# First layer of two feed-forward stages as three products of float16 halves, the low half made by GpSimd

## The chip, the core and the metric

The program runs on one core of one Trainium2 chip. The metric is the device time of one execution, in microseconds (us); less is better. The engines have one queue each: PE (TensorE, whose weight loads are listed apart as PEld), DVE (VectorE), ACT (ScalarE), POOL (GpSimd) and SP (SyncE, which here only issues DMAs). An engine takes its own instructions strictly in order and waits on semaphores for the others.

## The reference

Input `x` is 16 x 256 tokens of 128 features. Six stages add to it; the fourth and part of the fifth matter here. `_mha` is run twice, `a1` (self-attention) and `a2` (cross-attention), and each ends in a feed-forward part:

```python
x_out = x + o @ li1_w + li1_b
h = jax.nn.gelu(_ln(x_out, ln3_g, ln3_b) @ li2_w + li2_b, approximate=False)
return x_out + h @ li3_w + li3_b          # li2_w is 128 x 512, li3_w is 512 x 128
```

After the second of them comes a mixture of eight experts (softmax gate, each token to its best expert, at most 640 tokens for each), whose routing needs the finished tokens.

## The kernel before

All 4096 tokens stay in SBUF as 32 tiles of 128. The two feed-forward parts are two calls of `mha_ffn`, with the tags `bf` (after self-attention, the second feed-forward of the whole program) and `cf` (after cross-attention, the third). Each call walks over `NB` = 8 groups of 4 tiles, one group in one step `n`, and a step has 4 slots. In slot `m` of step `n` PE makes hidden block `m` of group `n`, called product (n, m) below: 128 x 512 weights-by-tokens, one bank of PSUM. ACT applies Gelu to each block (`scalar_hidden`, L1309). In slot 1 PE transposes the normalised tokens of group n+1 (L1220), and ACT applies gain and offset and writes them as `zT` (L1321) for the next step. In slots 2 and 3 PE makes the closing products of group n-1 (L1234, eight fp32 products a slot, each recorded as two MATMUL rows; so are the 512-column products of L1198). DVE adds bias and residual (L1246, L1252), computes the statistics of group n+2 (L151, L155, L160), GpSimd raises them to -1/2 (`gpsimd_rstd`, L171), and DVE normalises (L188).

`zT` has two buffers. In this program memory of an earlier stage is used again, so that `zT` of the even groups carries the name `b_w_wv` in the profile, and the two buffers of `z` the names `b_w_wq` and `b_w_wk`. Likewise `f_h_wl` is at times the scaled attention output. Digits at the end of names are left out in the profile.

Each engine's program is written out in order; no scheduler moves anything. Around the eight steps lie the last slots of the stage before (`last_slot`, `before....`) and the first slots of the stage after (`next_slot`, `after....`). What matters of that:

- On GpSimd, step 0 of `bf` holds `after.gpsimd_split(i)` for i = 0, 1, 2: it waits for all weights of the cross-attention stage (`c_w_...`, loaded by SP) and then splits three of them into float16 halves (L1950, L1952). They stand ahead of the slots of step 0.
- In `cf`, steps from 3 on also hold the routing of group n-3: PE transposes the tokens (L2486, in slot 3 of the step before), ACT copies them (L2522), PE makes the gate logits in slot 0 (L2494, L2497), DVE takes maximum, index and counts (`vector_first`, L2445 to L2457), PE makes the places in slot 2 (L2509, L2512), DVE the row numbers, and GpSimd sends the rows by four indirect DMAs (L2412). `vector_first` stands on DVE's queue behind the closing addition (L1246, L2430) and the statistics of the newest finished group.

The f16-halves form is already used elsewhere: the first feed-forward stage makes each product of 128 x 512 as three (L951, L952, L953), with the low half made by DVE.

## Time and profile before

| | us |
|---|---|
| device time, median of 3 runs | 1406.42 |
| lowest and highest of them | 1405.67, 1414.69 |
| span of the profiled execution, first to last instruction | 1400.8 |
| PE busy | 1315.5 |
| DVE busy | 980.5 |
| ACT busy | 853.3 |
| POOL busy | 665.9 |

The profiled execution's own device time is not listed apart; its span is 5.6 us under the median of the runs and 4.9 us under the lowest, and what lies around the span is not touched by the kernel's text. A busy PE is not a PE at its peak: matmuls overlap and their ends are modelled, so that a pitch between two starts is a better duration than a row's own length. The stage `bf` runs from about 942 to 1014 us of the span, `cf` from about 1205 to 1292 us.

### The profile page before, as it was taken

The page shows a single profiled execution, that of the slowest core. Times are in us where ns is not written, and L with a number is a line of the kernel's source. Part 1 is how long each engine was busy: PE and PEld are TensorE (multiplying, and loading weights), DVE is VectorE, ACT ScalarE, POOL GpSimd, SP SyncE. Part 2 cuts the span into 40 slices and gives each one's busy share as a digit, 9 for nine tenths or more (in the row PEclk, how much of TensorE's full clock was granted, in tenths as well). Part 3 has the DMA queues.
Part 4 walks back from the last instruction along what each step waited for, and adds up shares of the span by engine and source line. Part 5 has one row for each costly group of instructions (what it writes and reads, how often), then busy time and mean ns, then how long its engine had stood idle before and what let it go on. Part 6 is the DMA issues. An engine that isn't in the chain of part 4 may idle for free.

```text
span 1400.8 us, 44205 instructions
## 1 busy us (share of the span) xinstructions
PE 1315.5 (94%) x18555; PEld 862.1 (62%) x18558; DVE 980.5 (70%) x2242; ACT 853.3 (61%) x1349; POOL 665.9 (48%) x1134
## 2 busy tenths in 40 slices
PE   6999999988999998989999999998989999999995
PEld 4455555554555554456777777666767777677585
DVE  7788888875555554668888888664568887876243
ACT  3678777876665665567777777653466666532352
POOL 4465666542000002246666666453347776455265
PEclk8899999998999999999999999999999999999898
DMA  7000000000600000000110000011001111022461
GB/s 229 3 4 3 4 3 2 4 3 2 173 0 1 1 1 1 1 3 18 33 33 18 33 33 18 33 48 46 1 33 48 44 51 49 32 94 85 134 172 44
DMA packets 54742, 53.85 MB, mean 38 GB/s; under 512 B 8857, under 2 KB 48797, under 8 KB 54290
## 3 DMA queue, kind: packets, MB, share of 16 engines
q1 hardware_dynamic: 50642, 44.20, 10.2%
q0 software_dynamic: 2816, 6.11, 1.2%
q8 instruction: 148, 2.42, 0.7%
q10 hardware_dynamic: 1088, 0.72, 0.2%
q14 instruction: 48, 0.39, 0.1%
HBM read 20.34 MB, written 14.49 MB: 25 GB/s over the span
## 4 chain that ended last, share of the span: by engine, by line
PE 73%; DVE 12%; POOL 6%; ACT 3%; issue 3%; DMA 1%; SPq 1%; POOLq 0%; DVEq 0%; ACTq 0%
PE psum L1572 6%; DVE a_nm L623 4%; PE psum L1600 4%; PE psum L1234 4%; PE psum L960 4%; PE psum L961 4%; PE psum L962 4%; PE psum L1198 3%; PE psum L2623 3%; PE psum L535 2%; PE psum L1543 2%; PE psum L381 2%; PE psum L1584 2%; DVE c_nm L2113 2%; PE psum L2598 1%
## 5 line engine op out<-in xcount | busy, mean ns | idle before, releaser
L1655 DVE TENSOR_REDUCE b_nm<-psum 128x4 f16<-128x1024 f32 x128 | 156.5, 1223 | 52.3 <-PE psum L1577 51.6
L740 ACT ACTIVATE a_prob<-psum 128x768 f32<-128x768 f32 (+1 forms) x160 | 136.1, 853 | 51.1 <-PE psum L467 49.4
L792 POOL TENSOR_SCALAR_AFFINE_SELECT a_prob<-a_prob 128x512 f32<-128x512 f32 x128 | 84.2, 658 | 109.1 <-ACT a_prob L740 109.0
L623 DVE TENSOR_REDUCE a_nm<-psum 128x4 f16<-128x1024 f32 (+1 forms) x96 | 117.1, 1221 | 25.9 <-PE psum L480 24.7
L171 POOL TENSOR_TENSOR f_ln_rstd<-f_ln_tmp,pow_half 128x4 f32<-128x4 f32 x24 | 26.3, 1097 | 200.6 <-DVE f_ln_tmp L160 200.5
L1088 ACT ACTIVATE xo_sb<-psum,f_w_h_s 128x512 f32<-128x512 f32 x64 | 44.0, 688 | 88.3 <-PE psum L962 88.3
L1572 PE MATMUL psum<-b_QTh,b_KTh 32*128 32x256 f16 x512 | 70.4, 272 | 7.3 <-DVE b_nm L1655 5.2
L1577 PE MATMUL psum<-b_KTh,b_QTh 32*128 32x256 f16 x512 | 70.6, 273 | 0.0
L1572 PE MATMUL psum<-b_QTh,b_KTl 32*128 32x256 f16 x512 | 69.3, 268 | 0.0
L1572 PE MATMUL psum<-b_QTl,b_KTh 32*128 32x256 f16 x512 | 69.3, 268 | 0.0
L1577 PE MATMUL psum<-b_KTl,b_QTh 32*128 32x256 f16 x512 | 69.3, 268 | 0.0
L1577 PE MATMUL psum<-b_KTh,b_QTl 32*128 32x256 f16 x512 | 69.3, 268 | 0.0
L2741 POOL DMA_INDIRECT out_dram<-m_ys,m_number x40 | 42.1, 1053 | 42.7 <-DVE m_ys L2666 33.2
L1741 ACT ACTIVATE f_hT0h<-psum 128x1024 f32<-128x1024 f32 x32 | 32.7, 1023 | 45.2 <-PE psum L1584 45.2
L1029 DVE TENSOR_TENSOR f_hT1l<-xo_sb,f_hT1h 128x512 f16<-128x512 f32 x32 | 22.1, 692 | 47.7 <-ACT f_hT1h L1089 47.7
L1778 POOL TENSOR_SCALAR_AFFINE_SELECT b_late<-f_hT0h 128x256 f32<-128x256 f32 x64 | 36.9, 599 | 37.2 <-ACT f_hT0h L1741 37.2
L1029 DVE TENSOR_TENSOR f_hlastl<-xo_sb,f_hlasth 128x512 f16<-128x512 f32 x32 | 22.1, 692 | 46.2 <-ACT f_hlasth L1089 46.2
L960 PE MATMUL psum<-f_hT0h,f_h_wh 128*128 128x512 f16 x128 | 49.3, 385 | 5.3 <-DVE f_hT0l L1023 5.2
L618 DVE TENSOR_REDUCE a_nm<-psum 128x8 f16<-128x512 f32 x64 | 41.0, 683 | 13.1 <-PE psum L519 13.1
L961 PE MATMUL psum<-f_hT0l,f_h_wh 128*128 128x512 f16 x128 | 49.3, 385 | 0.0
L962 PE MATMUL psum<-f_hT0h,f_h_wl 128*128 128x512 f16 x128 | 49.2, 384 | 0.0
L1584 PE MATMUL psum<-b_nmT,b_group_row 32*128 32x256 f16 x512 | 48.9, 268 | 0.0
(457 smaller groups left out, 4644.0 us busy)
## 6 DMA issues: line engine op xcount, KB each, us to landing
f_h_wh<-b_rden SPq DMA_DIRECT2D x64, 128.0 KB, 2.1
f_h_wh<-c_rden SPq DMA_DIRECT2D x64, 128.0 KB, 2.1
expert_in<-empty SPq DMA_DIRECT2D x8, 662.5 KB, 10.2
m_xt<-expert_in SPq DMA_DIRECT2D x7, 662.5 KB, 5.8
m_w<-in_L_ffn_w_dram SPq DMA_DIRECT2D x16, 256.0 KB, 2.5
x_sb<-in_x_dram SPq DMA_DIRECT2D x8, 256.0 KB, 4.3
f_w_h_w<-in_L_ffn_h_w_dram SPq DMA_DIRECT2D x2, 1024.0 KB, 7.7
out_dram<-m_send SPq DMA_DIRECT2D x8, 256.0 KB, 2.4
```

The costliest lines, as they stand in the source:

```text
L623: nc.vector.tensor_reduce(out, psum[:, banks, :].rearrange("p i (a b) -> p i a b", a=groups), X, ALU.max, negate=True).then_inc(max_done, 1)
L740: nc.scalar.activation(prob[unit % 5][:, :, 0:width], psum[:, first:first + 2, 0:width], ACT.Exp, scale=SCALE).then_inc(exp_done, 1)
L792: nc.gpsimd.affine_select(out=diagonal, in_=diagonal, compare_op=ALU.is_ge, fill=0.0, base=0, pattern=[[0, 4], [1, P]], channel_multiplier ...
L960: nc.tensor.matmul(bank, wh[:, k, m * P:m * P + P], xh[:, k, :], start=(k == 0), stop=False)
L961: nc.tensor.matmul(bank, wh[:, k, m * P:m * P + P], xl[:, k, :], start=False, stop=False)
L962: inst = nc.tensor.matmul(bank, wl[:, k, m * P:m * P + P], xh[:, k, :], start=False, stop=(k == K4 - 1))
L1234: inst = nc.tensor.matmul(bank[:, to], hT[n % 2][:, k, to], li3[:, k, :], start=(t == 0 and k == 0), stop=True, skip_group_check=True)
L1572: t.matmul(psum[:, first_bank + i, to], key[r, g, own], q[r, g, :], start=(k + first + second == 0), stop=False, skip_group_check=True)
L1577: inst = t.matmul(psum[:, 2 + i, to], q[r, g, own], key[r, g, :], start=(k + first + second == 0), stop=(first == 1), skip_group_check=True)
L1584: inst = t.matmul(psum[:, first_bank + i, k * T:k * T + T], self.group_row[r, g, :], self.nmT[n % 2][r, :], start=False, stop=True, skip_g ...
L1600: inst = t.matmul(self.pr.psum[D * j:D * j + D, 6, 0:T], self.group_col[:, g, :], self.prob[(unit + j // 2) % 4][:, j % 2, kb * T:kb * T + ...
L1655: v.tensor_reduce(self.nm[:, :, :].rearrange("p t (j r) -> p j t r", r=32)[:, 2 * e:2 * e + 2, :, g], self.pr.psum[:, 2:4, :].rearrange("p ...
```

## The change

Product (n, m) in fp32 becomes three products in float16 that add up in one bank: high weights by high tokens, low weights by high tokens, high weights by low tokens. The high half is the value rounded to float16, the low half what is left. The weights are split once for each call: the high half by ACT (`li2h`), the low half by GpSimd (`li2l`). The tokens are split in every step: ACT writes the high half from PSUM (`zTh`), then once more the fp32 value (`zT`, now one buffer), and GpSimd subtracts (`gpsimd_low`, `zTl`). The third product of slot 0 waits for it. The closing products stay fp32.

```diff
@@ mha_ffn_weights
+    w.halves = [pr.sb(f"{tag}_li2{x}", [P, HID], F16, mem) for x in "hl"]
@@ mha_ffn
-    zT = [tiles[2], pr.sb(tag + "_zT1", [P, N4], F32, mem)]
+    zT = tiles[2]
+    zTh, zTl = ([pr.sb(f"{tag}_zT{x}{i}", [P, N4], F16, mem) for i in range(2)] for x in "hl")
+    li2h, li2l = w.halves
@@ tensor_program
                     if slot == 0:
-                        nc.tensor.wait_ge(zT_ready, n + 1)
+                        nc.tensor.wait_ge(zT_high, n + 1)
+                    if u == 0:
+                        nc.tensor.wait_ge(li2_low, 1)
                     if u >= 3:
                         nc.tensor.wait_ge(act_done, u - 2)
-                    nc.tensor.matmul(psum[:, u % 3, :], li2[:, slot * P:slot * P + P], zT[n % 2][:, :], start=True,
-                                     stop=True).then_inc(full, 1)
+                    bank, cols = psum[:, u % 3, :], slice(slot * P, slot * P + P)
+                    nc.tensor.matmul(bank, li2h[:, cols], zTh[n % 2][:, :], start=True, stop=False)
+                    nc.tensor.matmul(bank, li2l[:, cols], zTh[n % 2][:, :], start=False, stop=False)
+                    if slot == 0:
+                        nc.tensor.wait_ge(zT_low, n + 1)
+                    nc.tensor.matmul(bank, li2h[:, cols], zTl[n % 2][:, :], start=False, stop=True).then_inc(full, 1)
@@ scalar_program
+        nc.scalar.activation(li2h[:, :], li2[:, :], ACT.Copy).then_inc(li2_high, 1)
...
-                    nc.scalar.activation(zT[(n + 1) % 2][:, :], psum[:, 3, :], ACT.Identity, bias=w["cols"][:, 1, :],
+                    nc.scalar.activation(zTh[(n + 1) % 2][:, :], psum[:, 3, :], ACT.Identity, bias=w["cols"][:, 1, :],
+                                         scale=w["cols"][:, 0, :]).then_inc(zT_high, 1)
+                    if n >= 0:
+                        nc.scalar.wait_ge(zT_low, n + 1)
+                    nc.scalar.activation(zT[:, :], psum[:, 3, :], ACT.Identity, bias=w["cols"][:, 1, :],
                                          scale=w["cols"][:, 0, :]).then_inc(zT_ready, 1)
@@ gpsimd_program
+    def gpsimd_low(n):
+        nc.gpsimd.wait_ge(zT_ready, n + 1)
+        nc.gpsimd.tensor_tensor(zTl[n % 2][:, :], zT[:, :], zTh[n % 2][:, :], ALU.subtract).then_inc(zT_low, 1)
+
     def gpsimd_program():
         for s in range(before.tail_gpsimd, before.steps):
             before.gpsimd_slot(s)
             for n in before.RSTDS.get(s, ()):
                 ln.gpsimd_rstd(n)
+        nc.gpsimd.wait_ge(li2_high, 1)
+        nc.gpsimd.tensor_tensor(li2l[:, :], li2[:, :], li2h[:, :], ALU.subtract).then_inc(li2_low, 1)
+        gpsimd_low(0)
         for n in range(LAST + 1):
...
                 if next_slot(n, slot) is not None:
                     after.gpsimd_slot(next_slot(n, slot))
+                if slot == 2 and n + 1 < NB:
+                    gpsimd_low(n + 1)
```

GpSimd's queue at the start of `bf`, before the change. `f_ln_rstd` is `gpsimd_rstd` of groups 2 and 3, `c_wqh` to `c_wvl` are the three splits of `after.gpsimd_split`, and the other rows belong to the stage before.

```order
L1807 TENSOR_TENSOR u_sb<-u_sb,xo_sb 128x256 x2
L171 TENSOR_TENSOR f_ln_rstd<-f_ln_tmp,pow_half 128x4
L1950 CAST c_wqh<-c_w_wq 128x512
L1952 TENSOR_TENSOR c_wql<-c_w_wq,c_wqh 128x512
L1950 CAST c_wkh<-c_w_wk 64x512
L1952 TENSOR_TENSOR c_wkl<-c_w_wk,c_wkh 64x512
L1950 CAST c_wvh<-c_w_wv 64x512
L1952 TENSOR_TENSOR c_wvl<-c_w_wv,c_wvh 64x512
L1801 TENSOR_TENSOR xo_sb<-u_sb,b_w_li1_b 128x256
L171 TENSOR_TENSOR f_ln_rstd<-f_ln_tmp,pow_half 128x4
```

The same place after the change (`b_w_wv` is now the one fp32 buffer `zT`).

```order
L1831 TENSOR_TENSOR u_sb<-u_sb,xo_sb 128x256 x2
L1356 TENSOR_TENSOR bf_li2l<-bf_w_li2,bf_li2h 128x512
L1348 TENSOR_TENSOR bf_zTl0<-b_w_wv,bf_zTh0 128x512
L171 TENSOR_TENSOR f_ln_rstd<-f_ln_tmp,pow_half 128x4
L1974 CAST c_wqh<-c_w_wq 128x512
L1976 TENSOR_TENSOR c_wql<-c_w_wq,c_wqh 128x512
L1974 CAST c_wkh<-c_w_wk 64x512
L1976 TENSOR_TENSOR c_wkl<-c_w_wk,c_wkh 64x512
L1974 CAST c_wvh<-c_w_wv 64x512
L1976 TENSOR_TENSOR c_wvl<-c_w_wv,c_wvh 64x512
L1348 TENSOR_TENSOR bf_zTl1<-b_w_wv,bf_zTh1 128x512
L1825 TENSOR_TENSOR xo_sb<-u_sb,b_w_li1_b 128x256
```

The subtraction for group 0 stands ahead of the splits of the next stage's weights, that for group 1 behind them.

PE's queue at the same place, steps 0 and 1 of `bf`, after the change. Before it, each set of three rows of L1205, L1206 and L1209 was one product of L1198, and the rows between stood in the same order.

```order
L1230 MATMUL psum<-ident,b_w_wk 128x128 x4
L1205 MATMUL psum<-bf_zTh0,bf_li2h 128x512
L1206 MATMUL psum<-bf_zTh0,bf_li2l 128x512
L1209 MATMUL psum<-bf_zTl0,bf_li2h 128x512
L1205 MATMUL psum<-bf_zTh0,bf_li2h 128x512
L1206 MATMUL psum<-bf_zTh0,bf_li2l 128x512
L1209 MATMUL psum<-bf_zTl0,bf_li2h 128x512
L1205 MATMUL psum<-bf_zTh1,bf_li2h 128x512
L1206 MATMUL psum<-bf_zTh1,bf_li2l 128x512
L1209 MATMUL psum<-bf_zTl1,bf_li2h 128x512
```

Behind the last of these rows, which reads `bf_zTl1`, stands everything else that PE does.

## Rows read from the trace of the kernel before

**Rows 1.** Page, busy time; then the chain that ended last, by engine.
```profile
PE 1315.5 (94%) x18555; PEld 862.1 (62%) x18558; DVE 980.5 (70%) x2242; ACT 853.3 (61%) x1349; POOL 665.9 (48%) x1134
PE 73%; DVE 12%; POOL 6%; ACT 3%; issue 3%; DMA 1%; SPq 1%; POOLq 0%; DVEq 0%; ACTq 0%
```

**Rows 2.** Busy time by stretch, bf step 4, cf step 4: PE, PEld, DVE, ACT, POOL.
```profile
977.80:985.30 7.50, 7.50 (x47) 5.54 (x46) 5.20 (x17) 3.36 (x5) 2.45 (x3) 1.00 0.01 2
...
1238.49:1248.91 10.42, 10.42 (x70) 8.13 (x69) 8.43 (x43) 3.96 (x6) 6.59 (x7) 1.00 0.26 86
```

**Rows 3.** Chain in time (start, us, what), cf step 3: fp32 products, 2 records each.
```profile
1231.65 0.86 PE psum L1198 x2
```

**Rows 4.** Timeline (start, us), PE, first feed-forward stage: ten f16 products of 512 columns.
```profile
429.64 0.38 PE L953 MATMUL psum<-xo_sb,f_w_wl 128*128 128x512 f16 x1
...
431.58 0.38 PE L953 MATMUL psum<-xo_sb,f_w_wl 128*128 128x512 f16 x1
```

**Rows 5.** Timeline, POOL, start of bf, idle before it in brackets.
```profile
954.31 0.61 POOL L1950 CAST c_wqh<-c_w_wq 128x512 f16<-128x512 f32 x1 [7.62 <-DMA c_w_b<-in_L_xattn_ln_b_dram]
955.00 1.17 POOL L1952 TENSOR_TENSOR c_wql<-c_w_wq,c_wqh 128x512 f16<-128x512 f32 x1
...
958.58 1.15 POOL L1952 TENSOR_TENSOR c_wvl<-c_w_wv,c_wvh 64x512 f16<-64x512 f32 x1
```

**Rows 6.** Timeline, PE, steps 0 to 3 of bf.
```profile
945.79 1.88 PE L1198 MATMUL psum<-bf_zT,bf_w_li 128*128 128x512 f32 x4
949.20 2.02 PE L1543 MATMUL psum<-b_w_li,f_h_wl 128*128 128x128 f32 x16 [1.53 <-DVE f_h_wl L1690]
...
963.01 0.66 PE L1220 MATMUL psum<-ident,b_w_wk 128*128 128x128 f32 x4 [4.34 <-DVE b_w_wk L188]
...
970.44 1.88 PE L1198 MATMUL psum<-bf_zT,bf_w_li 128*128 128x512 f32 x4
```

**Rows 7.** Stretches of 1 us, PE alone: busy, granted clock.
```profile
963.00:964.00 1.00, 0.99 (x6) 1.00 0.00 0
964.00:965.00 1.00, 1.00 (x4) 0.51 0.00 0
...
967.00:968.00 1.00, 1.00 (x8) 0.78 0.00 0
...
1295.00:1296.00 1.00, 0.92 (x4) 0.56 0.37 136
...
1305.00:1306.00 1.00, 1.00 (x6) 0.82 0.45 152
```

**Rows 8.** Timeline, steps 6 and 7 of bf.
```profile
998.73 0.66 POOL L2237 TENSOR_TENSOR c_zTl<-c_zTw,c_zTh 128x256 f16<-128x256 f32 x1
...
1000.55 1.88 PE L1198 MATMUL psum<-bf_zT,bf_w_li 128*128 128x512 f32 x4
```

**Rows 9.** Timeline, start of cf: ACT, PE, POOL.
```profile
1204.20 0.78 ACT L1321 ACTIVATE b_w_wv<-psum,cf_w_cols 128x512 f32<-128x512 f32 x1
...
1205.03 1.12 PE L1198 MATMUL psum<-b_w_wv,cf_w_li 128*128 128x512 f32 x2 [0.93 <-ACT b_w_wv L1321]
...
1210.79 1.88 PE L1198 MATMUL psum<-cf_zT,cf_w_li 128*128 128x512 f32 x4
...
1212.89 0.77 POOL L2249 TENSOR_TENSOR x_sb<-x_sb,c_more 128x256 f32<-128x256 f32 x1
```

**Rows 10.** Timeline, routing in step 4 of cf.
```profile
1239.28 0.29 PEld L2494 LDWEIGHTS psum<-m_gate_b,ones 1*128 1x128 f32 x2 [0.76 <-ACT m_zT L2522]
...
1242.51 0.45 PEld L2509 LDWEIGHTS psum<-m_hot,m_earlier 128*128 128x128 f32 x2 [0.41 <-DVE m_carry L2457]
...
1242.77 0.30 PE L2509 MATMUL psum<-m_hot,m_earlier 128*128 128x32 f32 x2
```

**Rows 11.** Timeline, DVE normalising alone and beside POOL.
```profile
974.64 1.11 DVE L188 TENSOR_SCALAR b_w_wk<-xo_sb,f_ln_mv,f_ln_rstd 128x128 f32<-128x128 f32 x4 [1.19 <-POOL f_ln_rstd L171]
...
982.12 1.99 DVE L188 TENSOR_SCALAR b_w_wq<-xo_sb,f_ln_mv,f_ln_rstd 128x128 f32<-128x128 f32 x4 [0.71 <-POOL f_ln_rstd L171]
```

1 line of the change is left out of this document (added).

## The prediction, made before the changed kernel had run

> **What bounds the kernel now.** I read the page first. PE is busy 94% of the span, and the chain that ended last runs through it for 73% [rows 1]: whatever PE no longer does comes off the time, as long as nothing else is late then. The view by stretches asks that of each stage. In a middle step of `bf` PE is busy for all of 7.50 us, DVE for 5.20, ACT for 3.36, GpSimd for 2.45; in a routed step of `cf` PE for all of 10.42, DVE for 8.43, GpSimd for 6.59 [rows 2]. So both stages stand on PE in mid-stage. The timelines then say how near the next engine is, and there the stages differ: at its start `bf` waits on GpSimd, and the routed steps of `cf` are nearly tied with DVE.
>
> **The products.** One fp32 product takes 0.86 us (two records) [rows 3]. Ten f16 products of 512 columns start 0.216 us apart ((431.58 - 429.64) / 9) [rows 4], so three take 0.647. Each product saves 0.213 us; 8 steps x 4 slots x 2 stages are 64, together 13.6 us if all of it lay bare. It does not.
>
> **Start of `bf`, the largest term.** GpSimd's subtraction for group 1 stands behind the three splits of the next stage's weights. Before, GpSimd sat idle 7.62 us for those weights, started the first split at 954.31 and ended the last at 958.58 + 1.15 = 959.73 [rows 5]. None of this was felt by PE until the transposes of group 3 at 963.01, 4.34 us late through the power on GpSimd behind the splits [rows 6]. Now the subtraction for group 1, which costs 1.17 (a 128 x 512 subtraction with f16 result) [rows 5], ends at 960.9, and PE's third product of (1,0) waits for it. On PE's queue everything stands behind that product. PE reached (1,0) at 945.79 [rows 6]. The first step itself comes about a microsecond later (the first subtraction is done near 943.7), but that is lost in the wait: PE stands from about 947 to 961.0, 14 us.
>
> What is then still to do? Before, from 945.79 to 963.01 lay 17.22 us, with idle stretches of 1.53 and 4.34 [rows 6]: 11.35 of work, some 0.25 of it the modelled tails ahead of the idle stretches, so 11.1. It holds six products, (1,0) to (2,1), which save 1.28, and 0.43 of it (two of the f16 products of (1,0)) is done ahead of the wait: 9.4 are left. From the transposes to (3,0) it took 970.44 - 963.01 = 7.43, of which 1.7 was lost to the clock: it was granted at half (1.2 of 2.4 GHz) from 964 to within 967 to 968, 3.4 us [rows 7]. So 5.7 at full clock, less two products, 5.3. The new run to (3,0) is 961.0 + 9.4 + 5.3 = 975.7, and the clock comes on top. The trace has two bounds for that: a half-clock stretch of 3.4 us after the 4.34 us of idleness, and one of 9.5 us, from within 1295 to 1296 to within 1305 to 1306 [rows 7]. They cost 1.7 or 4.8; below that lies 0, should PE come back at full clock. I take 1.7, since the near row is the one in this stage with the same work behind it. (3,0) starts at 977.4 instead of 970.44: **+7.0 us**.
>
> **Rest of `bf`.** Steps 3 to 6 save 4 x 4 x 0.213 = 3.4. DVE's 5.20 us of work in a step [rows 2] fit into the 6.6 that are left, and its closing addition, for which PE's next closing products wait, has two products and the transposes as slack. Step 7 saves 0.85, but its low half is late. Before, GpSimd ended the cross-attention stage's own subtraction at 998.73 + 0.66 = 999.39 and PE began (7,0) at 1000.55 [rows 8]. ACT now writes `zT` twice (0.78 more, [rows 9]) ahead of what that subtraction needs, and begins 0.43 earlier; so GpSimd ends it at 999.7 and group 7's at 1000.9, while PE would want it at 1000.55 - 0.85 + 0.43 = 1000.1. That costs 0.8 of the 0.85. `bf` in all: 7.0 - 3.4 - 0.05 = **+3.5**.
>
> **Start of `cf`.** ACT has a copy of the weights and a second activation in its queue (at most 0.78 each [rows 9]), GpSimd two subtractions ahead of the first third product. (0,0) ends 1.8 later by that, since GpSimd gets the copied weights only at about 1204.9 (ACT's free time at 1204.2 and a copy, an estimate), and 1.17 + 1.17 follow with a wait for ACT between. Group 1 is worse: its subtraction stands behind the last output of cross-attention, which ends at 1212.89 + 0.77 = 1213.66 [rows 9], and so is done at 1214.85. The third product of (1,0) then ends at 1215.1, while before the product ended near 1210.96 + 0.86 = 1211.8 (it began within a row that starts at 1210.79 [rows 9]): +3.3. Seven further products up to (3,0) take 1.5 back: **+1.8**. PE stands still for about 2.6 us there; 1.53 in `bf` did not move the clock, 4.34 did [rows 6, 7]. The price lies between 0 and 1.7; I take 0, as busy work lies on both sides.
>
> **Routed steps of `cf`.** Here the saving is mostly hidden. In slot 0 the gate logits wait for ACT's copy of the transposed tokens, which frees the weight load at 1239.28, against PE's own 1239.35 (product (4,0) began at 1238.49, the stretch's start [rows 2, 10]): 0.07 can be won, not 0.21. In slot 2 the places wait for DVE's `m_carry`: the weight load was freed at 1242.51 and PE itself was ready at 1242.77 [rows 10]. DVE's chain begins with the end of the closing products of the step before and holds no product of the first layer, so it does not get shorter. From closing end to places 0.26 can be won, of 0.64. The product of slot 3 wins its 0.21 in full. That is 0.45 a step in steps 3 to 6, and 0.21 in step 7, where the places already waited for DVE: 2.0 instead of 4.3. `cf` in all: 1.8 - 2.0 = **-0.2**.
>
> **Other edits** cost nothing on the path. The second activation of each step ends before GpSimd is free; the subtraction in a routed step fits between the power and the indirect DMAs; in mid-`bf` it runs beside two slots of closing products. If that cover went, each costs at most its 1.17 in a step.
>
> **Sum.** +3.5 - 0.2 = +3.3 on a span of 1400.8, so 1404.1; with the 5.6 us between span and median, 1406.4 + 3.3 = **1409.7 us**. About 1% (14 us) is what a measurement of this kernel can tell from no change.
>
> **Rivals.**
> (a) *The saving lies bare after all*: PE is at 94% and neither wait counts. It takes -13.6: 1392.8. Against it stands the GpSimd queue, which no timing can turn round: the splits end at 959.7 and PE needs the subtraction at 946. 4%.
> (b) *The routed steps win in full*, because DVE's chain gets shorter with PE's: 2.3 less, 1407.4. For it speaks that PE has no idle time in these steps; against it the two weight loads freed by ACT and DVE within 0.26 us of PE. 15%.
> (c) *The clock*, slower than before: 14 us of idleness are followed by a long half-clock stretch, as at 1295 (+3.1), and the stall of `cf` brings a second one (+1.7): 1414.5. It decides once the half-clock stretch passes the 3.4 us of the trace. 20%.
> (d) *GpSimd and DVE get in each other's way.* Normalising four tiles takes DVE 1.11 us alone and 1.99 with GpSimd's multiplications beside it [rows 11]. Eleven middle steps get one more GpSimd subtraction each. Where the 0.88 falls into the chain ahead of the places, it is paid: in five routed steps 4.4, so 1414.1. Against it: the subtraction runs while the closing products do, ahead of that chain. 10%.
> The Trainium skill ("SBUF — State Buffer", "SBUF: two separate sides") has GpSimd and DVE take turns at a shared pair of SBUF ports, as an exclusive lock for a whole instruction. By it a DVE instruction can be held for the full subtraction, and the last figure would be 5 x 1.17 = 5.9 instead of 4.4; the 0.88 of the row is less than one GpSimd row of that length, so I leave it a rival.
> My own case has 46%, what is not named 5%.
>
> **Range.** The lower unknowns (full clock on return, routed steps in full) give 1409.7 - 1.7 - 2.3 = 1405.7, and a few us less for a stall of step 1 that is shorter than worked out; I go to 1403. Upwards (c) and (d) end at 1414.5 and 1414.1, both together near 1419; I stop at 1416. Faster by over 1%: (a), 4%. Slower by over 1% needs (c) and (d) together with some more: 5%. The rest, 91%, lies within.
>
> **What the changed profile would show.** The third product (L1209) of step 1 of `bf` waits some 14 us for GpSimd's `bf_zTl`, and the one-microsecond stretches show half clock behind it. (3,0) starts about 977.4. The pitch of steps 3 to 6 of `bf` is 6.6 us instead of 7.4 to 7.5. In `cf` (1,0) waits about 2.6 us, the routed step lasts about 10.0 instead of 10.42, with PE waiting ahead of the places for DVE's `m_carry`. The prediction is wrong if the weights of the cross-attention stage land earlier or later than at 954.3, if half clock lasts much longer than 3.4 us, or if the routed steps last 9.6 us.

## The result, and the profile after

| | before | after |
|---|---|---|
| median of the runs | 1406.05 us (4 runs, 1404.06 to 1414.69) | 1415.45 us (4 runs, 1414.05 to 1421.77) |
| ratio of the runs, with its 95% interval | | 1.0067 (1.0039 to 1.0095) |
| span of the profiled execution | 1400.8 us | 1412.3 us (its time: 1414.05) |

The change makes the kernel slower by 9.4 us in the medians and by 11.5 us between the two profiled spans. The predicted 1409.7 us had the sign right and a third of the size. In all runs but one that have both figures the device time is 1.7 to 1.8 us above the span. So the profiled execution of before took about 1402.5 us, 3.5 under its median, and that of after 1.4 under its own: some 2 of the 11.5 us come from the two executions that were profiled.

The page of the changed kernel, busy time by engine and the chain that ended last:

```profile
PE 1308.3 (93%) x18622; PEld 861.7 (61%) x18622; DVE 989.3 (70%) x2242; ACT 864.4 (61%) x1367; POOL 687.3 (49%) x1152
...
PE 69%; DVE 15%; POOL 7%; ACT 3%; issue 3%; DMA 1%; SPq 1%; POOLq 0%; DVEq 0%; ACTq 0%
```

Against [rows 1], TensorE has 7.2 us less to do (1315.5 to 1308.3), not the 13.6 that 64 cheaper products give: part of the rest is matmuls that now run at half clock. TensorE's share of the chain falls from 73% to 69%, and GpSimd's rises from 6% to 7%, VectorE's from 12% to 15%. So the work did become less, and the kernel waits more.

**Where the 11.5 us arise.** I laid the two timelines side by side at marks that both have, and read how far the changed kernel lags:

| mark | before | after | lag | predicted |
|---|---|---|---|---|
| first transposes of `bf` | 940.23 | 940.68 | 0.5 | 0 |
| (3,0) of `bf` | 970.44 | 977.84 | 7.4 | 7.0 |
| first `c_rden` of cross-attention | 1029.16 | 1033.48 | 4.3 | 3.5 |
| first transposes of `cf` | 1203.44 | 1210.24 | 6.8 | 3.5 |
| first transposes of the routed tokens | 1227.47 | 1239.93 | 12.5 | 5.3 |
| the same, sixth time | 1279.43 | 1290.87 | 11.4 | 3.3 |

The timeline of the changed kernel at the start of `bf`, first TensorE, then GpSimd (start, us, what; in brackets the idle time before it and what ended it):

```profile
961.48 0.61 PE L1209 MATMUL psum<-bf_zTl,bf_li2h 128*128 128x512 f16 x1 [12.49 <-POOL bf_zTl L1348]
...
977.84 0.38 PE L1205 MATMUL psum<-bf_zTh,bf_li2h 128*128 128x512 f16 x1
```

```profile
954.92 0.61 POOL L1974 CAST c_wqh<-c_w_wq 128x512 f16<-128x512 f32 x1 [7.78 <-DMA c_w_b<-in_L_xattn_ln_b_dram]
...
959.17 1.14 POOL L1976 TENSOR_TENSOR c_wvl<-c_w_wv,c_wvh 64x512 f16<-64x512 f32 x1
960.28 1.14 POOL L1348 TENSOR_TENSOR bf_zTl<-b_w_wv,bf_zTh 128x512 f16<-128x512 f32 x1
```

This is what [rows 5, 6] become. The split still starts when the weights land (954.92, before 954.31), the low half of group 1 comes behind all three splits, and the closing product of (1,0), the first record here, waits 12.49 us for it. The granted clock around that wait, in stretches of 1 us of TensorE alone (busy, granted clock as a share of full speed):

```profile
945.00:946.00 1.00, 1.00 (x5) 0.50 0.86 164
...
951.00:952.00 1.00, 0.00 (x0) 0.80 0.23 37
...
961.00:962.00 1.00, 0.52 (x2) 0.50 0.00 0
...
965.00:966.00 1.00, 1.00 (x10) 0.88 0.00 0
```

The clock went to half (1.2 of 2.4 GHz) while TensorE stood, and stayed there for 3.8 us of the work that followed (961.48 to 965.24, since 0.88 over the last of these stretches is 0.24 us at half). [rows 7] had 3.4 us. There is an earlier stretch at half clock too, at 945, behind the two short waits of the first step; it lies ahead of the long wait and costs nothing.

The start of `cf`: TensorE, GpSimd and the granted clock.

```profile
1213.15 0.38 PE L1205 MATMUL psum<-cf_zTh,cf_li2h 128*128 128x512 f16 x1 [2.26 <-POOL cf_li2l L1356]
...
1214.17 0.41 PE L1209 MATMUL psum<-cf_zTl,cf_li2h 128*128 128x512 f16 x1 [0.43 <-POOL cf_zTl L1348]
1214.40 3.58 PE L2031 MATMUL psum<-c_w_li,f_h_wl 128*128 128x128 f32 x16
...
1223.72 0.39 PE L1209 MATMUL psum<-cf_zTl,cf_li2h 128*128 128x512 f16 x1 [2.93 <-POOL cf_zTl L1348]
```

```profile
1211.55 1.46 POOL L1356 TENSOR_TENSOR cf_li2l<-cf_w_li,cf_li2h 128x512 f16<-128x512 f32 x1 [0.93 <-ACT cf_li2h L1323]
1212.97 1.15 POOL L1348 TENSOR_TENSOR cf_zTl<-b_w_wv,cf_zTh 128x512 f16<-128x512 f32 x1
1217.80 1.01 POOL L171 TENSOR_TENSOR f_ln_rstd<-f_ln_tmp,pow_half 128x4 f32<-128x4 f32 x1 [3.68 <-DVE f_ln_tmp L160]
...
1221.80 0.76 POOL L2273 TENSOR_TENSOR x_sb<-x_sb,c_more 128x256 f32<-128x256 f32 x1
1222.52 1.15 POOL L1348 TENSOR_TENSOR cf_zTl<-b_w_wv,cf_zTh 128x512 f16<-128x512 f32 x1
```

```profile
1215.00:1216.00 1.00, 1.00 (x7) 0.50 0.00 0
...
1226.00:1227.00 1.00, 1.00 (x5) 0.50 0.00 0
```

Against [rows 9]: (0,0) starts at 1213.15 after an idle time of 2.26 us for the low half of the weights, where the fp32 product started after 0.93 us. The low half of group 1 starts at 1222.52, behind the sum that ends at 1222.56 by its record, and costs TensorE 2.93 us. Each of the two waits is followed by a stretch at half clock while TensorE is fully busy, 3.4 us long each by the shares of the first and the last us (0.71 and 0.58 around the first, 0.83 and 0.96 around the second), so the work in each takes 1.7 us longer; cross-attention's sixteen output products that begin at 1214.40 take 3.58 us instead of 1.95.

VectorE's rows say where the late low half comes from. It normalises four tiles for the next transposes (L188), first in the kernel before, then in the changed one:

```profile
1204.70 1.11 DVE L188 TENSOR_SCALAR b_w_wk<-xo_sb,f_ln_mv,f_ln_rstd 128x128 f32<-128x128 f32 x4 [0.91 <-POOL f_ln_rstd L171]
```

```profile
1211.91 2.80 DVE L188 TENSOR_SCALAR b_w_wk<-xo_sb,f_ln_mv,f_ln_rstd 128x128 f32<-128x128 f32 x4
```

The 2.80 us lie beside GpSimd's two subtractions. The next reciprocal and the statistics stand behind it on VectorE's queue, and GpSimd's root waits for them (1217.80, after 3.68 us of idleness). From there GpSimd has no gap until the low half of group 1 is done. Counted from the transposes, that root begins 7.56 us in, where it began 5.45 us in before: 2.1 us later, 1.7 of them in the normalising. The six profiles in which both subtractions stand at this place (after, low1_first, cf_only, splits_late, lnx_first, cf_two) have 2.80 to 2.89 us for it, the five in which no subtraction runs there (before, bf_only, before_splits_late, late_groups, bf_only_late) 1.11 or 1.12; all_early, where one is left beside it, has 1.99, and lows_early, where that one begins as the normalising ends, 1.11. TensorE is not in this chain; that is read from the rows, as no run moved the normalising alone. So its first stretch at half clock only shortened the wait behind it, and of the two stretches only the second is seen in the time.

A routed step, from one set of token transposes to the next:

```profile
1260.68 0.60 PE L2510 MATMUL psum<-ident,m_send 128*128 128x128 f32 x4
...
1265.31 0.41 PE L2533 MATMUL psum<-m_hot,m_earlier 128*128 128x32 f32 x2 [0.21 <-DVE m_carry L2481]
...
1270.75 0.60 PE L2510 MATMUL psum<-ident,m_send 128*128 128x128 f32 x4
```

It lasts 10.07 us; before, 10.42 [rows 2]. TensorE now waits ahead of the places for VectorE's `m_carry`, as [rows 10] suggested it would.

### The profile page after: what moved, and what is told of

It reads as the page before. It is cut to its first block, busy times and chain, and to the rows that moved or that the text cites. A ratio compares the mean times of both kernels' runs of the same rounds, so it can differ in the third digit from the quotient of the medians.

```text
span 1412.3 us, 44372 instructions
## 1 busy us (share of the span) xinstructions
PE 1308.3 (93%) x18622; PEld 861.7 (61%) x18622; DVE 989.3 (70%) x2242; ACT 864.4 (61%) x1367; POOL 687.3 (49%) x1152
## 4 chain that ended last, share of the span: by engine, by line
PE 69%; DVE 15%; POOL 7%; ACT 3%; issue 3%; DMA 1%; SPq 1%; POOLq 0%; DVEq 0%; ACTq 0%
PE psum L1596 6%; DVE a_nm L623 4%; PE psum L1624 4%; PE psum L960 4%; PE psum L962 4%; PE psum L961 4%; PE psum L1244 3%; PE psum L2647 3%; PE psum L1567 2%; PE psum L381 2%; PE psum L535 2%; PE psum L1608 2%; DVE c_nm L2137 1%; PE psum L2622 1%; PE psum L1547 1%
```

## The experiments

All times are compared with runs of the kernel before on the same chip at the same time; its median was 1406.39 us in the first set of four kernels, 1405.08 in the second, 1406.46 in the third. For each profile I also give the length of three pieces: `bf` from its first transposes to the start of its last closing products, `cf` from its first transposes to those of the routed tokens (its start), and the five routed steps that follow. An execution can reach `bf` a few us earlier or later (940.2 to 945.4 in these profiles), in code that no kernel here changes, so the pieces tell more than spans do. The changed kernel's own runs are from a fourth set, with 1406.05 us for the kernel before. Differences between kernels of different sets are therefore good to a us or so, and where two intervals of the table overlap, the order of the two kernels is not shown by their times.

| kernel | median | ratio to before (95%) | `bf` | start of `cf` | five routed steps |
|---|---|---|---|---|---|
| before | 1406.05 | | 70.33 | 24.03 | 51.96 |
| after | 1415.45 | 1.0067 (1.0039 to 1.0095) | 74.26 | 29.69 | 50.94 |
| low1_first | 1413.24 | 1.0053 (1.0031 to 1.0076) | 71.76 | 29.64 | 50.97 |
| bf_only | 1409.56 | 1.0016 (0.9998 to 1.0035) | 74.24 | 24.36 | 51.98 |
| cf_only | 1410.00 | 1.0023 (0.9995 to 1.0051) | 71.33 | 29.20 | 50.99 |
| lows_early | 1408.65 | 1.0011 (0.9991 to 1.0031) | 71.54 | 24.30 | 51.42 |
| splits_late | 1405.75 | 1.0005 (0.9988 to 1.0022) | 62.52 | 29.88 | 50.99 |
| before_splits_late | 1400.30 | 0.9962 (0.9949 to 0.9975) | 66.11 | 24.03 | 51.97 |
| all_early | 1399.19 | 0.9951 (0.9938 to 0.9964) | 62.92 | 25.85 | 51.56 |
| lnx_first | 1428.01 | 1.0158 (1.0145 to 1.0171) | 74.16 | 29.72 | 50.99 |
| late_groups | 1399.34 | 0.9939 (0.9914 to 0.9963) | 64.48 | 23.69 | 53.96 |
| bf_only_late | 1396.34 | 0.9919 (0.9888 to 0.9950) | 62.92 | 24.47 | 51.97 |
| cf_two | 1413.35 | 1.0045 (1.0027 to 1.0063) | 74.13 | 28.40 | 52.67 |

### The place of one low half (low1_first)

```diff
+            if n == 0 and after:
+                gpsimd_low(1)
             if n == 0 and after:
                 for i in range(3):
                     after.gpsimd_split(i)
...
-                if slot == 2 and n + 1 < NB:
+                if slot == 2 and n + 1 < NB and not (n == 0 and after):
                     gpsimd_low(n + 1)
```

> One instruction of the changed kernel is moved: in the first step of the second feed-forward GpSimd forms the low half of tile group 1 ahead of the three weight splits of cross-attention, not behind them. Theory (place in GpSimd's queue): the 12.49 us for which TensorE stood before the closing product of (1,0) is the wait of these splits for the weights' DMA (landed at 954.92), so nearly all of it goes; (3,0) comes at 970.5 to 971.5 us instead of 977.84, as in the kernel before (970.44), and the time falls by 6 to 7.5 us, from 1415.4 to about 1408.5. Rival (clock): the loss is the half-clock stretch that the added waits of the first two steps set off, and it stays; then only the part that the clock does not cover comes back, 1.5 to 3 us, and the time is 1412 to 1414. Rival (mutual blocking of GpSimd and VectorE): the low half now runs beside VectorE's normalisations and delays them, so that (3,0) stays at 975 or later, time 1413 or more.

1413.24 us: 2.2 less than the changed kernel, with overlapping intervals, not 6 to 7.5; `bf` is 2.5 us shorter in its profile. (3,0) starts at 977.20, which with the time lies within what both rivals had named. The expectation took it that one row was in the wrong place. The timeline shows TensorE's wait one step later:

```profile
968.16 0.61 PE L1209 MATMUL psum<-bf_zTl,bf_li2h 128*128 128x512 f16 x1 [7.98 <-POOL bf_zTl L1348]
```

```profile
949.66 1.16 POOL L1348 TENSOR_TENSOR bf_zTl<-b_w_wv,bf_zTh 128x512 f16<-128x512 f32 x1 [0.62 <-ACT b_w_wv L1336]
956.76 0.61 POOL L1976 CAST c_wqh<-c_w_wq 128x512 f16<-128x512 f32 x1 [5.95 <-DMA c_w_b<-in_L_xattn_ln_b_dram]
...
965.83 0.72 POOL L1833 TENSOR_TENSOR u_sb<-u_sb,xo_sb 128x256 f32<-128x256 f32 x1 [1.99 <-DVE xo_sb L1697]
966.51 1.60 POOL L1348 TENSOR_TENSOR bf_zTl<-b_w_wv,bf_zTh 128x512 f16<-128x512 f32 x1
```

The low half of group 1 was ready at 950.8 and the wait of 12.49 us is gone. The low half of group 2 stands behind the splits as well, and behind a self-attention sum that waits for VectorE, whose normalisation of group 3 waited 10.61 us for a root on GpSimd behind the same splits. So TensorE stood 7.98 us ahead of the closing product of (2,0), and the clock was at half for 5.9 us of the work behind (to 974.07). Neither rival names this wait; the part that the clock has in the loss was not taken apart. The stall was not one instruction's place but everything queued behind a wait for a DMA.

### The change in one stage alone (bf_only, cf_only)

```diff
-                        nc.tensor.wait_ge(zT_high, n + 1)
+                        nc.tensor.wait_ge(zT_high if halved else zT_ready, n + 1)
...
+                    else:
+                        nc.tensor.matmul(bank, li2[:, cols], zTs[n % 2][:, :], start=True, stop=True).then_inc(full, 1)
```

with `halved` true in one stage and false in the other.

> The change in the second feed-forward alone; the third runs its one fp32 product with the two fp32 transposed tiles, as in the kernel before. By the two traces' places the second feed-forward costs 0.46 + 6.94 - 3.08 = 4.3 us, and cross-attention behind it, whose code is unchanged, lost another 2.71 us. Theory A (cross-attention's loss comes with this change, by the moment at which it starts): 1406.1 + 7.0 = about 1413. Theory B (its loss is chance of one execution or comes with something in the third): 1406.1 + 4.3 = about 1410.4. Had the second feed-forward's three products paid for their waits, it would be 1406 or less.

> The change in the third feed-forward alone; the second as in the kernel before. By the traces its start costs 5.66 us (halves of the weights 2.3 us of idle TensorE, low half of group 1 2.9 us, two half-clock stretches of about 1.7 us each, less some 1.2 us for fewer columns' time) and the routed steps give 0.92 back: +4.7, so about 1410.8. Rival (a): if the start's cost hung on the later arrival from the second feed-forward, it is nearer what was predicted, +1.8 - 2.0 = -0.2, and the time is about 1406.

The medians are 3.2 and 3.6 us above the kernel before. bf_only lies by theory B (1410.4, not 1413): cross-attention's loss does not come on top in the mean of its runs, though its profile has 1.5 us of it (168.98 us from the first to the fifteenth `c_rden`, where cf_only has the 167.51 of before). Both intervals hold 1, just, but the profiles agree with them piece by piece: `bf` takes 74.24 us in the one and `cf` starts in 29.20 us in the other, as in the changed kernel. So the start of `cf` costs its 5.2 us of itself, with nothing late ahead of it; the rival of that run (that it would shrink to about zero) falls. Of cross-attention's 2.7 us below.

### The places of the low halves in `cf` (lows_early)

```diff
+        cf.split_sems = li2_high, li2_low = self.pr.sem("cf_li2_high"), self.pr.sem("cf_li2_low")
         for s in range(self.done + 1, self.tail):
             self.scalar_slot(s)
+            if s == self.U * (B - 3):
+                cf.arrived(nc.scalar)
+                nc.scalar.activation(high[:, :], cf["li2"][:, :], ACT.Copy).then_inc(li2_high, 1)
...
+            if s == self.U * (B - 3) + 2:
+                cf.arrived(nc.gpsimd)
+                nc.gpsimd.wait_ge(li2_high, 1)
+                nc.gpsimd.tensor_tensor(low[:, :], cf["li2"][:, :], high[:, :], ALU.subtract).then_inc(li2_low, 1)
```

and `gpsimd_low(1)` ahead of the slots of step 0 in both stages.

> All three places are moved: low half of group 1 ahead of the splits in the second feed-forward and ahead of cross-attention's last output sums in the third, and the halves of the third's first-layer weights formed inside cross-attention, three batches from its end. Theory (place): the second gives 6 to 7.5 us as in the run with that move alone; in the third TensorE's idle times of 2.26 and 2.93 us shrink to about 1 us each, worth 3 us, and if the clock then does not fall at 1214 and 1224 another 1.5 to 3.4 us come back. Time 1402 to 1406. Rival (clock alone): under 3 us in the second and none in the third, 1412 or more. Rival (blocking): a low half moved ahead of the output sums delays the sums behind it and with them VectorE's statistics of group 3, so the third's start gains nothing: 1408.

1408.65 us. The start of `cf` takes 24.30 us, 5.4 less than in the changed kernel and 0.3 more than with fp32 products. Its TensorE rows:

```profile
1214.28 0.39 PE L1206 MATMUL psum<-cf_zTh,cf_li2h 128*128 128x512 f16 x1 [0.93 <-ACT cf_zTh L1334]
...
1216.26 0.39 PE L1210 MATMUL psum<-cf_zTl,cf_li2h 128*128 128x512 f16 x1 [1.37 <-POOL cf_zTl L1350]
1216.48 1.95 PE L2036 MATMUL psum<-c_w_li,f_h_wl 128*128 128x128 f32 x16
...
1222.44 0.39 PE L1210 MATMUL psum<-cf_zTl,cf_li2h 128*128 128x512 f16 x1 [1.20 <-POOL cf_zTl L1350]
```

```profile
1217.00:1218.00 1.00, 1.00 (x11) 1.00 0.00 0
...
1223.00:1224.00 1.00, 1.00 (x9) 1.00 0.00 0
```

The waits are 0.93, 1.37 and 1.20 us instead of 2.26, 0.43 and 2.93, and the clock stays full. Of the 5.4 us, 3.7 come back ahead of the end of (1,0) (9.97 us after the transposes instead of 13.70) and 1.7 behind it, where the changed kernel has its second stretch at half clock. The late wait thus cost twice, for itself and for the clock behind it, and with the moves both went. VectorE normalises in 1.11 us again, with no weight subtraction beside it. The run made two moves in `cf` at once, and what each gives alone was not measured. Against the theory's 1402 to 1406 the median is 3 us too high: `bf` still has the stall of low1_first.

### The splits behind the work of step 2 (splits_late, before_splits_late, all_early)

```diff
-            if n == 0 and after:
-                for i in range(3):
-                    after.gpsimd_split(i)
             for slot in range(SLOTS):
...
+            if n == 2 and after:
+                for i in range(3):
+                    after.gpsimd_split(i)
```

in the changed kernel, in the kernel before, and in the changed kernel together with the moves of lows_early in `cf`.

> The changed kernel with the three splits of cross-attention's weights behind GpSimd's work of step 2 of the second feed-forward, not ahead of step 0's. With the low half of group 1 alone ahead of them, TensorE's wait of 12.49 us had turned into one of 7.98 us before the closing product of (2,0), again behind the splits, and VectorE's third normalisation waited 10.6 us for a reciprocal root queued there too. Theory (what is queued behind the DMA's landing): with nothing behind them both waits go, TensorE runs the second feed-forward at a pitch of 6.6 us from step 1 on, and the stage gives back the 7.0 us and 4 to 5 us of idle that the kernel before has at the same place: 10 to 12 us off 1415.4, so 1403 to 1406. Rival (clock): the clock falls during the first step's short waits anyway and the stage keeps 3 to 4 us: 1407 to 1409. Rival: the splits are late for cross-attention's first projections in step 6 and the wait is there: 1410 or more.

> The kernel before, with its fp32 first layer, and the same move of the splits. It shows what the move is worth without the three products. In the profile of before the closing products of group 1 start 12.35 us behind those of group 0 where the later pitch is about 7.4 to 8.2, so 4 to 5 us are lost there; theory: they come back, 1401.5 to 1402.5. Then the three products in both feed-forwards, compared with this, still cost 2 to 4 us with splits late. Rival: the gap is TensorE's other work (self-attention's last outputs), not a wait, and the time stays at 1406.

> Splits late in the second feed-forward; in the third the halves of the weights formed inside cross-attention and the low half of group 1 ahead of the output sums. The third's start took 24.30 us with these two moves against 29.69 in the changed kernel and 24.03 in the kernel before. Theory (place in the queues is all that the change lost): 1415.4 - 11 - 5.4 = about 1399, some 7 us under the kernel before; the products then save nearly what they should. Rival (the remaining loss is in cross-attention's pitch, 12.0 us instead of 11.75 in several batches): 1401 to 1403.

splits_late: 1405.75 us, 9.7 less than the changed kernel (8.7, each against the kernel before of its own set). TensorE waits for no half that stands behind the splits in the first steps of `bf`, and by its profile three steps have a pitch of 6.6 us from the second on; the next two have 7.75 and 7.51, with waits of 0.88 and 0.74 us for low halves that stand behind cross-attention's own work on GpSimd (GpSimd above, TensorE below):

```profile
956.23 1.16 POOL L1348 TENSOR_TENSOR bf_zTl<-b_w_wv,bf_zTh 128x512 f16<-128x512 f32 x1
...
963.14 0.61 POOL L1974 CAST c_wqh<-c_w_wq 128x512 f16<-128x512 f32 x1
```

```profile
952.65 0.60 PE L1230 MATMUL psum<-ident,b_w_wq 128*128 128x128 f32 x4
...
959.24 0.60 PE L1230 MATMUL psum<-ident,b_w_wk 128*128 128x128 f32 x4
965.84 0.60 PE L1230 MATMUL psum<-ident,b_w_wq 128*128 128x128 f32 x4
```

`bf` takes 62.52 us instead of 74.26. This profile is of the fastest of its 12 executions (1397.55 us), so its pieces may flatter it; the median is the safer number, and it lies 8.2 us above this execution.

before_splits_late: 1400.30 us, 4.8 less than the kernel before, 1 us better than expected. So the kernel before paid for the same queue: 66.11 us for `bf` instead of 70.33, which is the 4.34 us of [rows 6]. This is a gain that has nothing to do with halves. With the splits late in both, the three products take 3.6 us off `bf` (3.2 in the profiles of all_early and bf_only_late), and that is what they are worth there. In both feed-forwards they cost more than the 2 to 4 us expected: splits_late is 5.5 us slower than before_splits_late, and the intervals lie apart. Its profile has only 1.3 us of that in the three pieces (3.6 won in `bf`, 5.9 lost at the start of `cf`, 1.0 won in the routed steps); the rest is not placed.

all_early: 1399.19 us, where 1399 was expected. It beats the kernel before by 0.49% (0.36% to 0.62%). But the kernel before with its splits moved is only 1.1 us behind it, which the intervals can't tell from nothing, though `bf` is 3.2 us shorter: start and five routed steps of `cf` take 77.4 us here and 76.0 there. 1.5 us of this is one stretch at half clock (1202.1 to 1205.5) that lows_early does not have; there the two pieces take 75.7 us. So in `cf` well placed products bring 0.3 us at best in these profiles.

### Where the products pay (late_groups, bf_only_late)

```diff
+                    if n < FIRST3:
+                        nc.tensor.matmul(bank, li2[:, cols], zTs[n % 2][:, :], start=True, stop=True).then_inc(full, 1)
+                    else:
```

with `FIRST3 = 2`; and bf_only with the splits late.

> Splits late, and both feed-forwards run tile groups 0 and 1 with the one fp32 product; the weights' halves are formed at the end of step 0 and the three products begin with group 2. So no closing product waits for a low half in the first two steps. Theory (the products save where their halves come early, and cost only at each stage's start): against the kernel before with splits late (1400.3) the second feed-forward saves 5 to 6 steps of 0.8 us and the third's routed steps their measured 0.35 us each over five, 1 us in sum; the third's start is no worse than 24.03 us: 1400.3 - 4.4 - 1.0 = about 1395. Rival (clock or blocking come with the products themselves, wherever they begin): 1399 to 1401, as with all lows early.

> Splits late, the three products in the second feed-forward alone. In the profiles the stage took 62.52 us from its first transposes to its last closing product with the products and 66.11 without them, both with splits late, so theory: 1400.3 - 3.6 = 1396.7, a little below the kernel with all places mended (1399.2), since the third feed-forward's products are worth nothing. Rival (the second stage's 3.6 us are handed back in cross-attention behind it, whose pitch goes to 12.0 us in some batches): 1399 to 1401.

bf_only_late: 1396.34 us where 1396.7 was expected, a ratio of 0.9919 (0.9888 to 0.9950): the lowest median of all, some 10 us under the kernel before in its own set of runs. Its interval just touches that of before_splits_late and overlaps those of all_early and late_groups. late_groups: 1399.34, 4 us above its expectation. Its start of `cf` is 23.69 us and four of its five routed steps last 10.07 to 10.09 us, but the first lasts 13.66 us, with TensorE nearly always busy and the clock at half from 1226.2 to 1233.1, one stretch of which is:

```profile
1228.00:1230.00 2.00, 2.00 (x11) 2.00 (x10) 1.93 (x13) 1.07 (x2) 0.70 (x1) 0.50 0.97 283
```

(busy time of TensorE, its weight load, VectorE, ScalarE and GpSimd, then the granted clock). The two waits ahead of it, at 1223.5 and 1224.2, are of 0.34 us each. Why the clock fell after so little is not settled; whether it does so in each execution, one profile can't tell.

### One product fewer in `cf` (cf_two)

```diff
-                    nc.tensor.matmul(bank, li2l[:, cols], zTh[n % 2][:, :], start=False, stop=False)
+                    if tag == 'bf':
+                        nc.tensor.matmul(bank, li2l[:, cols], zTh[n % 2][:, :], start=False, stop=False)
```

> The changed kernel without the product of the weights' low half in the third feed-forward: two f16 products a slot where there were three, so this part of the result is left out. TensorE has 4 x 0.216 = 0.86 us less in each routed step. Theory of the prediction (between the first products and the place product a routed step is bound by VectorE's routing; only what lies behind that wait passes on): the period falls by 0.2 to 0.25 us from 10.07, not by 0.86, the time by 1 to 2 us. Rival (b, TensorE bounds the routed steps throughout): 0.86 us a step, the period 9.2, the time 4.5 to 6 us less than 1415.

1413.35 us, 2.1 less, with overlapping intervals; the profile tells more. The routed step, then the granted clock in two stretches of 2 us:

```profile
1264.13 0.41 PE L2534 MATMUL psum<-m_hot,m_earlier 128*128 128x32 f32 x2 [0.64 <-DVE m_carry L2482]
```

```profile
1242.00:1244.00 2.00, 2.00 (x8) 0.50 0.62 187
1286.00:1288.00 2.00, 2.00 (x11) 0.50 0.03 8
```

TensorE now stands 0.64 us ahead of the places (0.21 in the changed kernel) until `m_carry` is there, and the middle steps last 9.85 to 9.89 us: 0.20 less, not 0.86. So three quarters of what comes off TensorE in a middle routed step goes into longer waits: 0.43 us more ahead of the places, for VectorE, and 0.23 more ahead of the gate logits, for ScalarE's copy (0.26 us now). The prediction's reading of these steps is confirmed, and rival (b) is excluded. The first and the last of the five steps lasted 11.57 and 11.50 us, which is why the column above shows no gain. In each of them lies a stretch of 3.4 us at half clock (from 1241.3 and from 1285.7), worth the 1.7 us by which it is too long; ahead of the first are waits of 0.83 and 0.25 us, ahead of the second one of 1.07.

### Cross-attention's pitch (lnx_first)

The code of cross-attention is the same before and after, yet from its first to its fifteenth `c_rden` it took 167.53 us before and 170.24 after. Two things are seen in the trace. One gap of 1.01 us in TensorE's issue, in the fourth batch, at a product where bf_only and lows_early have one of 0.70 and 1.02 and the kernel before has none. And a pitch of 12.0 us in five batches in which one small GpSimd instruction takes longer. The changed kernel:

```profile
1097.11 1.75 DVE L2165 RECIPROCAL c_rden<-psum 128x256 f32<-128x256 f32 x1
...
1109.10 1.75 DVE L2165 RECIPROCAL c_rden<-psum 128x256 f32<-128x256 f32 x1
...
1115.01 1.30 DVE L2173 TENSOR_TENSOR f_h_wl<-f_h_wh 128x1024 f32<-128x1024 f32 x1
```

```profile
1115.20 1.20 POOL L168 TENSOR_SCALAR c_lnx_tmp<-c_lnx_mv 128x2 f32<-128x2 f32 x1
```

and bf_only, where the pitch is 11.75 (1097.85 to 1109.60):

```profile
1115.70 0.23 POOL L168 TENSOR_SCALAR c_lnx_tmp<-c_lnx_mv 128x2 f32<-128x2 f32 x1
...
1116.70 0.96 POOL L168 TENSOR_SCALAR c_lni_tmp<-c_lni_mv 128x2 f32<-128x2 f32 x1
```

`c_lnx_tmp` works on 128 x 2 elements. It takes 0.23 us, and 1.20 where VectorE's product of two SBUF tensors of 128 x 1024 began 0.19 us ahead of it: it ends when that product ends. That takes the roots behind it, and VectorE's `c_z`, later by as much. Six profiles have it in three to five batches (five in the changed kernel's), nearly all at a pitch of 11.98 to 12.07 us; in six others (before, bf_only, cf_only, before_splits_late, all_early, bf_only_late) `c_lnx_tmp` is never held.

But a batch without it is not one without a meeting. In bf_only the same product of VectorE meets the small instruction two places further on, `c_lni_tmp`, which takes 0.96 us instead of 0.22. From the fifth to the twelfth batch, in each of the twelve profiles other than lnx_first, exactly one of the four small instructions `c_lnx_tmp`, `c_lnx_rstd`, `c_lni_tmp` and `c_lni_rstd` takes longer than it does alone, and the pitch less this extra time is 11.00 to 11.04 us in all 96 batches. So the pitch follows how long the meeting lasts. The eight batches take 94.6 us before and 95.9 after, with 6.5 and 7.8 us of such extra time: this is 1.4 of the 2.7 us. Another 1.2 lie in the fourth batch, the one with the gap in TensorE's issue.

The Trainium skill ("SBUF — State Buffer", "SBUF: two separate sides") says that a VectorE instruction with two SBUF inputs and a GpSimd instruction that reads SBUF exclude each other, that the first to start has the pair of ports for its whole length and that the other is blocked; by that rule 1.20 us is the rest of VectorE's instruction, and the trace agrees: the small one ends 0.09 us behind it. To take the meeting away I moved the small instruction ahead of GpSimd's output sums:

```diff
-        for _, n in self.parts(s, {0: -15}):
+        for _, n in self.parts(s, {0: -16}):
             self.ln_x.gpsimd_rstd(n)
```

> The changed kernel with one move in cross-attention only: the reciprocal root for the next batch's z is formed ahead of the four output sums in GpSimd's queue, not behind them. In the traces so far the pitch of a batch is 12.0 us where the small c_lnx_tmp of 128x2 takes 1.20 us beside VectorE's product of 128x1024, and 11.75 or less where it takes 0.23. Theory (the two share something while both read SBUF, and it decides by the moment at which they meet): the small instruction no longer meets that product, no batch has a pitch of 12.0 for that reason, and the time falls by 1 to 3 us, to 1413. Rival (chance of the DMA's landing): the pitch depends on when the broadcast lands, the mean of many runs does not move: 1415.

1428.01 us, 12.6 more than the changed kernel. Both theories expected at worst no change, so both fall as statements about this edit. The pitch rose to 13.05 us in nearly every batch:

```profile
1107.98 0.22 POOL L168 TENSOR_SCALAR c_lnx_tmp<-c_lnx_mv 128x2 f32<-128x2 f32 x1 [1.04 <-DVE c_lnx_mv L155]
...
1111.39 1.67 POOL L2273 TENSOR_TENSOR x_sb<-x_sb,c_more 128x256 f32<-128x256 f32 x1
1113.04 0.21 POOL L168 TENSOR_SCALAR c_lni_tmp<-c_lni_mv 128x2 f32<-128x2 f32 x1
```

GpSimd now waits 1.04 us for the statistics with the four sums queued behind it, and the last sum runs into the same VectorE product (1.67 us instead of 0.73), ahead of the next root. The meeting was moved, not removed, and a wait was added: 11.02 us, the 1.04 of the wait and the 0.94 by which the sum is longer are 13.0. So it is shown that the pitch of this stage hangs on the order on GpSimd and on the length of the meeting. What sets the phase in an execution, and with it that length, stays open: splits_late has three batches like the changed kernel's five and took 166.53 us over all of them, less than the kernel before, since its first batch was 1.4 us shorter.

## Why the prediction was right in sign and short by two thirds

**Products.** 0.213 us each was right: in mid-`bf` the pitch is 6.59 to 6.60 us (977.84 to 984.43, for one), where 6.6 was predicted.

**Start of `bf`: +7.0 predicted, +7.4 measured**, 0.5 of it from ahead of the stage. Mechanism, place and size held: the low half was done at 961.42 (961.0 worked out). TensorE stopped at 948.99, not 947, since the stage began 0.5 us late and the clock had already fallen once, behind the short waits of the first step (1.7 us), so the wait was 12.49 us instead of 14; and the stretch at half clock behind it lasted 3.8 us, against the 3.4 taken from [rows 7]. Put down to one instruction, though, the stall was read too narrowly: low1_first shows the next low half behind the same wait.

**Rest of `bf`: -3.45 predicted, -3.1 measured.** Steps 3 to 5 gave what was said. Step 6 waited 0.52 us for a low half behind cross-attention's roots on GpSimd, which was not foreseen, and step 7 waited 0.46 behind its subtraction, where 0.8 was predicted.

**Cross-attention: 0 predicted, +2.5 measured.** No term stood here, since no code changes. But the profile of before already had both signs of it: pitches between 11.3 and 12.5 us with the same instructions, and GpSimd rows of one form at 0.22 and at 1.23 us. Such a stage should have had bounds of a us or two on either side. 1.4 us of the loss are longer meetings between VectorE and GpSimd, 1.2 the fourth batch. It is partly of the one execution: bf_only's median has no room for it.

**Start of `cf`: +1.8 predicted, +5.7 measured.** This is the term that failed. Its first wait was right: counted from the transposes, (0,0) ended 1.7 us later than before (4.15 instead of 2.45; 1.8 was worked out). (1,0) ended 12.14 us later (1223.94 against 1211.8), 5.3 more than the 6.8 at the transposes, where 3.3 was predicted. That puts 2.0 of the missing 3.9 us ahead of this point, and the other 1.8 behind it.

The 2.0 us are the late low half. The prediction took cross-attention's sums to end on GpSimd when they ended before, and they ended 2.1 us later, behind statistics that VectorE had late because it normalised in 2.80 us instead of 1.11 beside GpSimd's two new subtractions. "Other edits cost nothing on the path" is the sentence that failed here. The wait of 2.93 us is near the "about 2.6" by luck: the first stretch at half clock brought TensorE to it some 1.6 us late, and without that it would have been about 4.6.

The 1.8 us are the clock, where 0 was taken between bounds of 0 and 1.7. It fell twice for 3.4 us, and the second stretch was paid in full. The reason given for 0, that busy work lies on both sides, was none, since both stretches began within a us of a wait with just such work around it. Behind (1,0) lows_early, whose clock held in its profile with waits of 0.93, 1.37 and 1.20 us, takes 14.33 us to the routed transposes, the changed kernel 15.99. all_early, with 0.93 and 1.29, lost the clock once all the same (the same sixteen products took 3.54 us, the start 25.85).

**Routed steps: -2.0 predicted, -1.0 measured.** The mechanism held (cf_two). The size was 0.35 a step instead of 0.45, and the first routed step won nothing: it lasted 10.64 us with 0.80 us of waiting for `m_carry`. VectorE normalised just ahead of its closing addition in 2.92 us (1237.81), where it took 2.06 before (1224.49), and so came to the chain of the places 0.5 us later after the transposes than before.

The rivals: (a) is out by 22.7 us. (b) is excluded. (c) had a longer stretch in `bf`, which did not come (3.8 us), and one in `cf`, which came and cost its 1.7; its total, 1414.5, is the nearest of all to the measured 1415.45, by half of its mechanism and so by luck. (Its row at 1295 was misread: by the shares 0.56 and 0.82 that stretch lasts 10.2 us, not 9.5, and would cost 5.1.) (d), 0.88 us paid in each routed step, did not come in four of them: the steps got shorter. But the mutual blocking that it named is real, and it was paid in three places: 2.1 us at the start of `cf`, part of the gain of the first routed step, and 1.4 us in cross-attention, where no instruction had been added. With its price in the wrong step and its chance at 10%, it was the largest thing that the forecast left out.

In sum, +0.8 us against the forecast come from `bf` and the stage ahead of it, +2.5 from cross-attention, +3.9 from the start of `cf`, +1.0 from the routed steps: 8.2, the difference between 11.5 and 3.3. The median missed the forecast by 5.8. Some 2 us of the difference are the two profiled executions: the forecast added 5.6 us between span and median, of which only 1.7 are time outside the span, and the rest was a profiled execution faster than its median.

## What to carry to other kernels

Before a cheaper product is bought with an instruction on a helper engine, walk that engine's queue from the top: whatever stands behind a wait for a DMA is late as a whole, and moving that wait (here the three splits: 5 us in the kernel before, 9 to 10 in the changed one) may be worth more than the product. An operand that is made in a chain of three (high, full, low) belongs where the stage already runs, or ahead of it in the stage before, and only in stages that TensorE bounds: in `bf` the products are worth 3.2 to 3.6 us, in `cf`, nearly tied with VectorE, next to nothing. A new GpSimd instruction has a second price, the VectorE instruction beside it: ask what waits for that one (here 1.7 us longer, and a low half came 2.1 us late by it). And each wait that a change adds to a busy TensorE should be priced with and without a stretch at half clock behind it, here 1.7 us where no later wait takes it up.

## What the runs showed of the hardware that I had not expected

- The granted clock fell to half after idle times of 2.26 and 0.43 us and of 2.93 us, between stretches of full work (1214.4 and 1224.7), for 3.4 us each; after 0.93 and 1.37 us it held in one profile, after 0.93 and 1.29 it fell in another, and after two waits of 0.34 it fell for 6.8 us in a third.
- VectorE's normalising of four tiles (128 x 128 each) took 1.11 us alone, 1.99 beside one GpSimd subtraction of 128 x 512 and 2.80 beside two.
- A GpSimd instruction on 128 x 2 elements took 1.20 us instead of 0.23 when VectorE's product of two SBUF tensors had begun 0.19 us ahead. In 96 batches exactly one of four such small instructions was held each time, for 0.4 to 1.1 us, and the pitch was 11.00 to 11.04 us and that. Which one is held, and how long, differs from batch to batch, and from execution to execution of one piece of code.
- One and the same instruction stream reached `bf` between 940.2 and 945.4 us, and splits_late varied by 14.6 us in 12 executions, with a mean granted clock between 0.955 and 0.978.
